# One queue entry per token, sorted by its pair of experts, instead of two entries sorted by expert

## The diff under test

A token now has one queue entry, in the region of its unordered pair of experts (28 pairs), with its two scores in the order of the experts' numbers and its row number in the output. Blocks have 128 rows (at most 91), and each applies the shared expert and both experts of its pair, taking their weights in place by registers that TensorE loads. The rows of a block stay on partitions, hidden values are transposed before the down projection, and the three products accumulate in one PSUM tile. VectorE adds the token itself, four blocks at a time are normalised, and GpSimd scatters them to the output. The second DRAM tensor, the SBUF copy of all tokens and the last stage are gone. The plan of the blocks is computed with one block per partition and turned into a row by three small matmuls; 28 pads, half of them issued by ScalarE, follow the counts.

```diff
-BS = 2 * P
-CAP = NB * T + BS
-NULL = E * CAP
-BLOCKS = TOPK * NB * T // BS + E - 1
+PAIRS = E * (E - 1) // 2
+PAIR_OF = [(lo, hi) for hi in range(1, E) for lo in range(hi)]
+BS = P
+CAP = 72 * P
+NULL = PAIRS * CAP
+BLOCKS = NB * T // BS + PAIRS - 1
 ROW = D + 4
-SCORE, FIRST, WHERE = D, D + 2, D + 3
+SCORE, WHERE = D, D + 2
 NOWHERE = 1 << 20
-RING3 = 8
-NG4 = C // G
+RING3 = 16
+BATCH = 4
...
-                    for k in range(TOPK):
-                        pool.indirect_dma_start(queue_dram, bass.IndirectOffsetOnAxis(ap=slot[:, rg % 2, i, k:k + 1], axis=0),
-                                                x1g[:, rg, i], None).then_inc(s_queue[rg], 16)
+                    pool.indirect_dma_start(queue_dram, bass.IndirectOffsetOnAxis(ap=slot[:, rg % 2, i:i + 1], axis=0),
+                                            x1g[:, rg, i], None).then_inc(s_queue[rg], 16)
...
+            def gate_bit(h):
+                dve.wait_ge(s_topi, done(h, 1))
+                dve.tensor_tensor(bit[:], one_u[:], top8i[:, :, 0:TOPK], ALU.logical_shift_left).then_inc(s_bit, 1)
+            def gate_code(h):
+                dve.wait_ge(s_bit, done(h, 1))
+                dve.tensor_tensor(code[:], bit[:, :, 0], bit[:, :, 1], ALU.add).then_inc(s_code, 1)
+            def gate_below(h):
+                i0, i1 = top8i[:, :, 0], top8i[:, :, 1]
+                dve.tensor_tensor(below[:, :, 0], i0, i1, ALU.is_lt)
+                dve.tensor_tensor(below[:, :, 1], i1, i0, ALU.is_lt).then_inc(s_below, 1)
             def gate_hot(h):
-                dve.wait_ge(s_topi, done(h, 1))
-                dve.tensor_tensor(hot[:], iota_e.unsqueeze(1).unsqueeze(1).to_broadcast([P, G, TOPK, E]),
-                                  top8i[:, :, 0:TOPK].unsqueeze(3).to_broadcast([P, G, TOPK, E]),
-                                  ALU.is_equal).then_inc(s_hot, 1)
...
+            def gate_larger(h):
+                dve.wait_ge(s_score, done(h, 1))
+                dve.wait_ge(s_below, done(h, 1))
+                dve.tensor_tensor(larger[:], below[:], score[:, :, 0:1].to_broadcast([P, G, TOPK]), ALU.mult).then_inc(s_larger, 1)
+            def gate_meta(h, rh):
+                dve.wait_ge(s_larger, done(h, 1))
+                dve.tensor_tensor(x1g[:, rh, :, SCORE:SCORE + TOPK], larger[:], score[:, :, 1:2].to_broadcast([P, G, TOPK]),
+                                  ALU.max).then_inc(s_meta, 1)
+            def gate_hot_places(h):
                 dve.wait_ge(s_pos, done(h, 1))
-                dve.tensor_tensor(qpos[:], ps_s[:, 1], ebase.unsqueeze(1).to_broadcast([P, G, E]), ALU.add).then_inc(s_qpos, 1)
-            def gate_hot_places(h):
-                dve.wait_ge(s_qpos, done(h, 1))
-                dve.tensor_tensor(hpos[:], hot[:], qpos[:].unsqueeze(2).to_broadcast([P, G, TOPK, E]), ALU.mult).then_inc(s_hpos, 1)
+                dve.tensor_tensor(hpos[:], hot[:], ps_pos, ALU.mult).then_inc(s_hpos, 1)
...
+            sp.dma_start(queue_dram[NULL:NULL + BS, :], pad[:]).then_inc(s_padded, 16)
+            sp.wait_ge(s_tab, TABLE)
+            for j in range(PAIRS // 2):
+                row = sp.value_load(pad_at[0:1, j:j + 1], min_val=j * CAP, max_val=j * CAP + NB * T)
+                sp.dma_start(queue_dram[bass.ds(row, BS), :], pad[:]).then_inc(s_padded, 16)
+            sp.wait_ge(s_padded, 16 * (PAIRS + 1))
...
+                    wait(sp, s_back[rb], ring_count(b - RING3, rb, RING3, 16))
+                    row = sp.value_load(plan_i[0:1, 0, bass.ds(b, 1)], min_val=0, max_val=NULL)
+                    sp.dma_start(xs[:, rb], queue_dram[bass.ds(row, BS), :]).then_inc(s_xs[rb], 16)
...
-            def give_back(t, r):
-                b, rb = t - 2, (r - 2) % RING3
-                if has(b):
-                    apart(pool, upto(b))
-                    pool.wait_ge(s_ys, upto(b))
-                    pool.wait_ge(s_where, upto(b))
-                    for u in range(2):
-                        pool.indirect_dma_start(back_dram, bass.IndirectOffsetOnAxis(ap=where[:, rb, u:u + 1], axis=0),
-                                                ys[:, rb % RING, u], None, bounds_check=NB * T * TOPK - 1,
-                                                oob_is_err=False).then_inc(s_back[rb], 16)
-            over_blocks(pool, give_back, BLOCKS + 2)
             def body(t, r):
-                if has(t, NG4):
-                    pool.wait_ge(s_yb[r], ring_count(t, r, RING, 16))
-                    wait(pool, s_o, upto(t - 2, NG4))
-                    pool.tensor_tensor(ysum[:, r % 2], yb[:, r, :, 0], yb[:, r, :, 1], ALU.add).then_inc(s_ysum, 1)
-                g, rg = t - 3, (r - 3) % RING
-                if has(g, NG4):
-                    pool.wait_ge(s_lve, upto(g, NG4))
-                    wait(pool, s_on, upto(g - RING, NG4))
-                    pool.tensor_tensor(l_rs[:, rg], l_ve[:, rg], minus_half[:, 0:G], ALU.pow).then_inc(s_lrs, 1)
-            over_output(pool, body, NG4 + 3)
+                b, rb = t - 4, (r - 4) % RING3
+                if has(b) and batch_of(b, rb):
+                    first = rb - rb % BATCH
+                    apart(pool, batches(b, rb))
+                    pool.wait_ge(s_ove, batches(b, rb))
+                    pool.tensor_tensor(o_rs[:, first:rb + 1], o_ve[:, first:rb + 1], minus_half[:, first:rb + 1],
+                                       ALU.pow).then_inc(s_ors, 1)
+                    apart(pool, batches(b, rb))
+                    pool.wait_ge(s_on, batches(b, rb))
+                    for k in range(first, rb + 1):
+                        pool.indirect_dma_start(out_rows, bass.IndirectOffsetOnAxis(ap=xs[:, k, WHERE:WHERE + 1].bitcast(U32), axis=0),
+                                                xs[:, k, 0:D], None, bounds_check=NB * T - 1,
+                                                oob_is_err=False).then_inc(s_back[k], 16)
+            over_blocks(pool, body, BLOCKS + 4)
...
+            dve.tensor_copy(n_j[:], ps_s_flat[:, 0:PAIRS]).then_inc(s_tab, 1)
+            dve.wait_ge(s_tab, 1)
...
+            dve.tensor_tensor_scan(end[:], unit[:], nblk[:], 0.0, ALU.mult, ALU.add).then_inc(s_plan, 1)
...
+            dve.wait_ge(s_plan, PLAN + 1)
+            with nc.allow_low_precision(reason="whole numbers below 2 ** 24"):
+                dve.tensor_copy(plan_i[:], ps_z[0:1, 0:3]).then_inc(s_planned, 1)
...
+            def weighed(b, rb):
+                q = rb % 2
+                dve.wait_ge(s_silu, upto(b))
+                wait(dve, s_hidt, upto(b - 2))
+                dve.tensor_tensor(hid[:, q, 0], silu[:, q, 0], ps_ha[q][:, 1], ALU.mult)
+                dve.scalar_tensor_tensor(hid[:, q, 1], ps_ha[q][:, 3], xs[:, rb, SCORE:SCORE + 1], silu[:, q, 1], ALU.mult, ALU.mult)
+                dve.scalar_tensor_tensor(hid[:, q, 2], ps_hb[q][:, 1], xs[:, rb, SCORE + 1:SCORE + 2], silu[:, q, 2],
+                                         ALU.mult, ALU.mult).then_inc(s_hid, 1)
+            def total(b, rb):
+                dve.wait_ge(s_omm, upto(b))
+                dve.tensor_tensor(xs[:, rb, 0:D], xs[:, rb, 0:D], ps_o, ALU.add).then_inc(s_o, 1)
+            def moments(b, rb):
+                apart(dve, upto(b))
+                dve.wait_ge(s_o, upto(b))
+                dve.bn_stats(o_st[:, rb], xs[:, rb, 0:D]).then_inc(s_ost, 1)
+            def moments_of_batch(b, rb):
+                apart(dve, upto(b))
+                dve.wait_ge(s_ost, upto(b))
+                for k in range(rb - rb % BATCH, rb + 1):
+                    ins = dve.bn_aggr(o_mv[:, k], o_st[:, k])
+                ins.then_inc(s_omv, 1)
+            def variances(b, rb):
+                first = rb - rb % BATCH
+                dve.wait_ge(s_omv, batches(b, rb))
+                dve.tensor_scalar(o_ve[:, first:rb + 1], o_mv[:, first:rb + 1, 1], EPS_OUT, None, ALU.add).then_inc(s_ove, 1)
+            def normal_batch(b, rb):
+                dve.wait_ge(s_ors, batches(b, rb))
+                for k in range(rb - rb % BATCH, rb + 1):
+                    ins = dve.tensor_scalar(xs[:, k, 0:D], xs[:, k, 0:D], o_mv[:, k, 0:1], o_rs[:, k:k + 1],
+                                            ALU.subtract, ALU.mult)
+                ins.then_inc(s_on, 1)
             def body(t, r):
+                b, rb = t - 3, (r - 3) % RING3
                 if has(b):
+                    total(b, rb)
                 b, rb = t - 1, (r - 1) % RING3
                 if has(b):
+                    weighed(b, rb)
+                b, rb = t - 3, (r - 3) % RING3
+                if has(b):
+                    moments(b, rb)
+                    if batch_of(b, rb):
+                        moments_of_batch(b, rb)
+                        variances(b, rb)
+                b, rb = t - 4, (r - 4) % RING3
+                if has(b) and batch_of(b, rb):
+                    normal_batch(b, rb)
+            over_blocks(dve, body, BLOCKS + 4)
...
+            for j in range(PAIRS // 2, PAIRS):
```

(219 more changed lines are left out.)

258 lines of the change are left out of this document (37 added, 221 removed).

## The program it belongs to

```python
x = layer_norm(x + attention(x))       # local attention, windows of 3, 16 heads, GELU projection
scores = softmax(x @ gate_w.T)         # 8 experts
top_scores, sel = top_k(scores, 2)
for each of the two chosen experts e of a token, with its score s:
    xe = x * s
    routed += (silu(xe @ w1[e]) * (xe @ w3[e])) @ w2[e]
shared = (silu(x @ w1s) * (x @ w3s)) @ w2s
out = layer_norm(x + shared + routed)
```

## Where the time went without the edit

| What | Before |
| --- | --- |
| median of 3 runs | 578.72 us (578.1 to 579.31) |
| profiled execution: its span (the only time that its page gives) | 576.7 us |
| PE busy (TensorE matmul) | 440.3 us, 76% |
| DVE busy (VectorE) | 413.6 us, 72% |
| ACT busy (ScalarE) | 367.8 us, 64% |
| POOL busy (GpSimd) | 363.1 us, 63% |
| queue scatters, POOL, x128 | 124.6 us, 973 ns each |
| scatters of results, POOL, x142 | 139.6 us, 983 ns each |
| DMA traffic | 60.48 MB, 105 GB/s |

### Profiler output for the unedited kernel

One profiled execution on the slowest core, in us unless ns is written; L12 is line 12 of the kernel. 1 busy time (PEld: TensorE's weight loads), 2 busy tenths in 40 slices (PEclk: granted clock), 3 DMA queues, 4 the chain that ended last, 5 costly groups with the idle time before them and its releaser, 6 DMA issues.

```text
span 576.7 us, 12250 instructions
## 1 busy us (share of the span) xinstructions
PE 440.3 (76%) x2927; PEld 366.8 (64%) x2927; DVE 413.6 (72%) x1671; ACT 367.8 (64%) x834; POOL 363.1 (63%) x365
## 2 busy tenths in 40 slices
PE   2888999998998999977543699999999999730000
PEld 0456877888877888876431289998888888620000
DVE  4566867999989999995455168876767777612994
ACT  1443678887787888766620168877777777720367
POOL 1013132477777778777877337777777777775894
PEclk9999999998999999988555879999999999975555
DMA  7211001222222232212233244444444445115783
GB/s 224 95 38 55 2 20 56 66 90 93 89 94 78 72 110 76 75 56 68 65 98 128 74 112 137 132 126 129 126 127 127 124 126 148 44 42 192 225 311 147
DMA packets 47781, 60.48 MB, mean 105 GB/s; under 512 B 8138, under 2 KB 35283, under 8 KB 47610
## 3 DMA queue, kind: packets, MB, share of 16 engines
q1 hardware_dynamic: 39098, 42.95, 24.8%
q0 software_dynamic: 8640, 17.06, 8.4%
HBM read 29.14 MB, written 23.37 MB: 91 GB/s over the span
## 4 chain that ended last, share of the span: by engine, by line
PE 38%; DVE 19%; issue 15%; POOL 11%; DMA 10%; ACT 4%; SPq 1%; DVEq 1%; ACTq 0%; POOLq 0%
DMA back_dram<-ys,where 7%; POOL queue_dram L478 7%; PE ps_kv L1220 5%; PE ps_t L1159 4%; PE ps_kv L1084 4%; PE ps_y L1084 3%; DVE ln_st L694 3%; POOL back_dram L515 2%; DVE sc L577 2%; PE ps_kv L1222 2%; PE ps_q L1220 2%; PE ps_y L1220 2%; DVE l_st L892 2%; DMA x_both<-in_L_attn_input_feature 2%; PE ps_s L1230 2%
## 5 line engine op out<-in xcount | busy, mean ns | idle before, releaser
L515 POOL DMA_INDIRECT back_dram<-ys,where x142 | 139.6, 983 | 60.1 <-issue 36.6
L478 POOL DMA_INDIRECT queue_dram<-x1g,slot x128 | 124.6, 973 | 50.7 <-issue 44.6
L489 POOL TENSOR_TENSOR pv<-kv,prob 128x512 f32<-128x512 f32 x34 | 39.3, 1180 | 75.4 <-DVE prob L681 75.2
L1033 ACT ACTIVATE xsc<-xs,xscore 128x128 f32<-128x128 f32 x142 | 48.5, 391 | 29.3 <-DVE xscore L844 28.9
L1220 PE MATMUL ps_kv<-xsT,wst 128*128 128x256 f32 x142 | 47.1, 414 | 8.7 <-DVE xsT L859 8.1
L1159 PE MATMUL ps_t<-packed,pv 128*128 128x128 f32 x408 | 50.0, 280 | 3.4 <-POOL pv L489 1.3
L1159 PEld LDWEIGHTS ps_t<-packed,pv 128*128 128x128 f32 x408 | 48.1, 196 | 4.9 <-issue 3.5
L1050 ACT ACTIVATE silu<-ps_kv 128x384 f32<-128x384 f32 (+1 forms) x71 | 34.0, 479 | 24.8 <-PE ps_q L1222 11.0
L1068 ACT ACTIVATE kv<-x,l_nb,l_rs 128x128 f32<-128x128 f32 (+1 forms) x64 | 25.9, 480 | 33.9 <-DVE l_nb L905 33.8
L1084 PE MATMUL ps_y<-packed,at 128*128 128x128 f32 x256 | 41.1, 285 | 0.0
L1090 PE MATMUL ps_s<-ones 128*128 128x512 bf16 x89 | 25.9, 445 | 18.1 <-DVE b_row L799 9.7
(11 more groups left out here) (162 smaller groups left out, 1261.4 us busy)
## 6 DMA issues: line engine op xcount, KB each, us to landing
xs<-queue_dram SPq DMA_DIRECT2D x71, 132.0 KB
x_both<-back_dram SPq DMA_DIRECT2D x16, 512.0 KB, 4.7
x_both<-in_L_attn_input_feature SPq DMA_DIRECT2D x31, 256.0 KB, 3.0
x<-x1g SPq DMA_DIRECT2D x16, 256.0 KB, 2.8
xc<-x SPq DMA_DIRECT2D x64, 64.0 KB, 1.9
out<-kv SPq DMA_DIRECT2D x16, 256.0 KB, 2.3
back_dram<-ys,where POOLq DMA_INDIRECT x142, 2.2
queue_dram<-x1g,slot POOLq DMA_INDIRECT x128, 2.3
```

Of the source, the lines that this page charges most:

```text
L478: pool.indirect_dma_start(queue_dram, bass.IndirectOffsetOnAxis(ap=slot[:, rg % 2, i, k:k + 1], axis=0), x1g[:, rg, i], None).then_inc(s_q ...
L489: ins = pool.tensor_tensor(pv[:, j].rearrange("p g (h d) -> p g h d", h=HEADS), kv[:, G * rg + j:G * rg + j + G, 1].rearrange("p g (h d) - ...
L515: pool.indirect_dma_start(back_dram, bass.IndirectOffsetOnAxis(ap=where[:, rb, u:u + 1], axis=0), ys[:, rb % RING, u], None, bounds_check= ...
L1033: ins = act.activation(xsc[:, rb % 2, u], xs[:, rb, u, 0:D], ACT.Identity, scale=xscore[:, rb % RING, u:u + 1])
```

## Expected

It took GpSimd's queue scatters, then TensorE with GpSimd close behind in the block stage, then the closing read-back, sum and norm as bounds; 578.7 - 21 + 48 - 43 = about 563 us, 8 times in 10 between 538 and 596.

## Measured

The edit cost 23.7% of the run time.

The kernel after took 715.36 us (median of 4 runs, 715.02 to 717.77) against 578.6 us before (median of 4 runs): ratio 1.2366, 95% interval 1.234 to 1.2391. It is 137 us slower; 563 us had been forecast, with a range of 538 to 596.

The account below looks back on a forecast made before the run.

Parts of the forecast that it names:

- block stage: TensorE's 91 blocks instead of 71, at 2.7 us each: 246 us against some 198, 48 us lost.
- up to the first transpose of the block stage: Before the block stage: half the queue scatters go, last at about 300 us, pads mostly under TensorE's warm-up; 21 us gained.
- end of the kernel: After the blocks: 53 us of read-back, sum and norm become a last norm batch and four scatters, about 10; 43 gained.
- four expert numbers to load: In each block on TensorE: listed beside products of 2.4 to 2.7 us, with no time of its own.
- the strongest way to slower: Block stage: four-engine round trip or expert-number loads on TensorE's queue stretch blocks to 3.1 us, about 598 us; slower 0.23.
- The round trip through four engines: Block stage: a block's passage through four engines, named as one possible cause of a 3.1 us block, about 598 us.

## Afterwards

### Why the prediction was wrong

The main cause: TensorE's instruction queue, and not its array, set the pace of the block stage. The kernel after reads its two expert numbers from SBUF into registers twice a block, ahead of the up and ahead of the down projection, on the queue that must also hand over the products. A load takes 0.30 us, its bounds check follows, and a pair fills the queue for about 1.25 us. The array empties meanwhile. With all four loads a block left out (every block then used the same two experts, at fixed addresses), and every wait for data kept, the kernel took 575.9 us against 715.4, and a block 2.42 us against 3.98.

The sum, term by term, from the profiled executions (576.7 us before, 713.8 after):

| Term | Forecast | Measured | How it is read |
| --- | --- | --- | --- |
| up to the first transpose of the block stage | -21 | -1.8 | 329.5 to 327.7 us |
| block stage | +48 | +172.4 | 329.5 to 524.1 (results landed) before; 327.7 to 694.7 (last product) after |
| end of the kernel | -43 | -33.5 | 52.6 us before, 19.1 us after |
| sum | -16 | +137.1 | 713.8 - 576.7 |

**The block stage is the step that failed.** The prediction added the products of a block to 2.4 to 2.7 us, named "four expert numbers to load" beside that, and gave them no time. The products were sized well: without the loads a block takes 2.42 us. The stage before, put at some 198 us, took 194.6. The step that failed is that the loads would run beside the products at no cost: they stretched the block to 3.98 us. The prediction did name the loads on TensorE's queue as the strongest way to slower, but priced it at 3.1 us a block and 598 us; it is 3.98 us. The price was in the trace of the kernel before: ScalarE loaded one expert number a block there, with 71 loads of 0.28 us and checks of mostly 0.15 us more. That engine had time to spare (busy 64%), so nothing showed (its queue's records: ns min/median/max, first and last start in us):

```profile
L1042 ACTq FUSED_REGOPS  x127: 42/152/168, 330.8 to 506.6; - x127
L1042 ACTq TENSOR_LOAD <-b_expert x71: 273/279/483, 330.3 to 506.3; - x71
```

**How the cost divides.** Loads and checks whose values are not used make 669.0 us, 93 us over no loads. Using the values as addresses adds 46 us more. The queue's records of the four products that depend on them show 46 to 65 ns of arithmetic each, some 0.22 us of the 0.55 us a block by the pitches (3.98 against 3.43); what the rest is, no run shows. A product at a register address is not slower by itself: with the numbers loaded once for the whole stage, and the choice of experts left out, the kernel took 575.9 us. With the whole computation and one pair in most blocks instead of two (81 of 182 pairs taken out) it took 613.0 us, 1.26 us less for each pair.

The pairs are not all worth that. The 101 that were left, with the use of their values, cost only 37 us over no loads (613.0 against 575.9). An estimate from these figures: a block needs 1.25 us of the queue for each pair and some 1.4 us for the rest that the queue hands over (2.61 measured with one pair, less 1.25). With two pairs that is 3.9 us (3.98 measured). With none it is less than the 2.42 us that the products need, and the array sets the pace again.

The Trainium skill, "Perfetto Trace Analysis", section "Sequencer Loop", says that a sequencer pushes engine instructions into a queue and starts executing control instructions itself. The trace agrees: products follow 0.2 to 0.3 us behind the last check of a pair. The Trainium skill, "DMA: Bandwidth & Descriptors", section "Latency and other measured facts", gives about 600 ns as the floor of `tensor_load`. Here the load itself is recorded with 0.30 us, and one load with its check occupies the queue for about 0.63 us (half of 1.25); the Trainium skill does not say which of the two it means.

**The round trip through four engines was not the limit**, though the page of the profile put 67.2 us of TensorE's idle time down to VectorE's last product of the hidden values. In the program the up projection of a block waits for the hidden values of two blocks earlier, finished a whole block before. VectorE follows TensorE's down projection at a fixed distance, so its end fell 0.2 to 0.3 us ahead of the next product in block after block, and the profile names what came last. Without the loads the idle time vanishes with that wait still in place.

**The gain between the stages was given back.** The forecast was a gain of 21 us: the last queue scatter at 300 us and not at 321, and the 28 pads mostly under TensorE's warm-up. Half of the scatters did go, but the last one started at 311: the last four wait for the places that VectorE works out, and these come at 306.9. The pads did not fit under the warm-up, whose products end at 321.8: each pad is a register load, a check and a DMA issue, 1.09 us a piece on each of two queues (15.3 us for 14), and the first fetch waits for all of them and starts at 325.7 us. From the last scatter to the first transpose it took 16.7 us, against 8.5 before (321.0 to 329.5), so 1.8 of 21 us were left. Even that is not sure: in the four other kernels, which differ from the kernel after only in the block stage, the first transpose came at 329.7 to 331.0 us. No run shows what would be gained without the pads; the end of the warm-up leaves some 6 us at most (327.7 less 321.8, an estimate).

**The end was sized too short**: 19.1 us and not 10. The last seven scatters go out in two batches, each behind its own GpSimd power (0.9 to 1.0 us, the power -1/2 of the variances) and norm, and the closing drain of GpSimd's queue ends at 713.7 us, about 7 us after the sync engine had seen all scatters land (706.8 us).

Even with the loads free, the change would have been worth some 3 us by single runs (575.9 against 579.1 us): its block stage would still have been 30 us longer than before (329.8 to 554.9 us, 225.1 against 194.6), about what the removed last stage gave (33.5 us).

### What to carry to other kernels

Price a register load like an instruction of the queue that it stands in: here some 0.63 us with its check (half of a pair's 1.25). Add up what the queue does for one block and compare that with the work of the engine behind it: the larger of the two sets the pace. Load each number once and keep it, which gave 102 us here, and count the loads of a serial list of small DMAs too. The kernel before had the load on ScalarE, which also copied the weights to a fixed place; that was not tried for pairs. When an engine that everybody waits for is idle itself, list its queue's instructions before believing the releaser that the profile names.

### What the runs showed of the hardware that was not expected

- A load on TensorE's queue stops the hand-over of products behind it: one pair with its checks held it for about 1.25 us, and 81 pairs taken out gave back 1.26 us each on average. The 101 pairs that were left cost 37 us in all over no loads, with the use of their values.
- Products at register addresses ran as fast as at fixed ones: 2.42 us a block in both, with numbers that were loaded once.
- GpSimd's closing drain lasted 11.3 us (702.4 to 713.7 us), 7 us of it past the landing of its last scatter. It lasted 11.3 us in all five kernels that end with scatters, and 4.9 us in the kernel before.
